# Expert blocks between the tail steps of batch 1, with the experts' weights loaded into bias ring slots

## What was changed

Batch 0's tail steps start four half steps earlier, and its last group of value products is made two chunks at a time. The experts' weights are loaded by pairs as the last ring slots come free, and the first eight rounded parts are made by ScalarE during the last value products. The own and extra blocks are laid between the tail steps of batch 1 on TensorE, ScalarE and VectorE; all copies of turned rows and most `hidden` steps go to ScalarE (blocks 1, 3, 5, 12 and 13 stay on VectorE). The gathers come ahead of GpSimd's root for PROJECT, and `rests(0)` to `rests(3)` around that for FF2. The SBUF scopes are laid out anew, so that the own weights lie on four ring slots.

```diff
-FINISH_AT = (43, 44, 46, 47, 49, 50, 51, 52, 53, 55, 57, 59, 60, 62, 65, 67)
+FINISH_AT = (39, 40, 42, 43, 45, 46, 47, 48, 49, 51, 53, 55, 56, 60, 62, 64)
-LATE_AT = {0: TURN_H3, 2: ROUTE, 5: TURN_GATES, 7: GATED_BIAS}
-TURN_ROWS_AT = {0: 1, 4: 2, 8: 3}
+ON_VECTOR = (1, 3, 5, 12, 13)
...
         with ExitStack() as scope:
+            w_hi = shared("w_hi", [P, NE, 2 * FF])
+            extras = shared("extras", [P, 4, FT * S])
+            sorted_x = shared("sorted_x", [P, 2, FT * S])
             w_own = shared("w_own", [P, NE, 2 * FF])
-            w_hi = shared("w_hi", [P, NE, 2 * FF])
-            wide = shared("wide", [P, 6, FT * S])
...
+        def chunks_of(s):
+            group, k = divmod(s - LAG, QT)
+            if group != NG // B - 1:
+                return group, range(k, k + 1) if s >= LAG else range(0)
+            return group, range(2 * k, 2 * k + 2) if 2 * k < QT else range(0)
...
-            sp.wait_ge(pv_done, QT * (NG - 1))
-            for e in range(NE):
+            for e in range(0, NE, 2):
+                sp.wait_ge(tr_done, HG * (UNITS - RING + 1 + e // 2))
                 load_expert(e)
+                load_expert(e + 1)
...
 # GpSimd
-            finish(1, PROJECT)
             pool.wait_ge(extras_ready, 1)
             pool.wait_ge(pv_done, QT * NG)
             for k in range(EXTRA):
                 gather_extra(k)
+            finish(1, PROJECT)
+            rests(0)
+            rests(1)
+            rests(2)
             finish(1, FF2)
+            rests(3)
             finish(1, TURN_H3)
-            for e in range(NE):
+            for e in range(4, NE):
                 rests(e)
...
 # ScalarE, inside the attention loop
+                if UNITS < s < UNITS + LAG:
+                    high_part(2 * (s - UNITS) - 2)
+                    high_part(2 * (s - UNITS) - 1)
...
 # TensorE
-            for step in range(TURN_CTX0, FF2 + 1):
-                finish(1, step)
+            finish(1, TURN_CTX0)
+            finish(1, TURN_CTX1)
+            keep_busy(6, bank[0])
+            finish(1, TURN_BACK)
+            keep_busy(5, bank[0])
+            finish(1, PROJECT)
             turn_rows(0)
             up_block(0)
             up_block(1)
-            for i in range(BLOCKS):
-                if i + 2 < BLOCKS:
-                    up_block(i + 2)
-                down_block(i)
...
+            turn_rows(1)
+            up_block(2)
+            down_block(0)
+            down_block(1)
+            finish(1, TURN_H)
+            up_block(3)
+            for step in (FF1_0, FF1_1, FF1_2, FF1_3):
+                finish(1, step)
+            down_block(2)
+            up_block(4)
+            finish(1, FF2)
+            turn_rows(2)
+            up_block(5)
+            down_block(3)
+            up_block(6)
+            down_block(4)
+            down_block(5)
+            finish(1, TURN_H3)
+            up_block(7)
+            down_block(6)
+            up_block(8)
+            down_block(7)
+            finish(1, ROUTE)
+            up_block(9)
+            turn_rows(3)
+            down_block(8)
...
+            up_block(13)
+            down_block(12)
+            finish(1, GATED_BIAS)
+            up_block(14)
+            layer1(0, 0)
+            down_block(13)
+            layer1(0, 1)
+            down_block(14)
+            layer1(0, 2)
```

More of the change, by code:

```diff
@@ L186, in build @@
         with ExitStack() as scope:
+            w_hi = shared("w_hi", [P, NE, 2 * FF])
+            extras = shared("extras", [P, 4, FT * S])
+            sorted_x = shared("sorted_x", [P, 2, FT * S])
             w_own = shared("w_own", [P, NE, 2 * FF])
-            w_hi = shared("w_hi", [P, NE, 2 * FF])
-            wide = shared("wide", [P, 6, FT * S])
             h3_parts = shared("h3_parts", [P, 2, S])
         with ExitStack() as scope:
-            w_rest = shared("w_rest", [P, NE, 2 * FF])
             shared("kept_for_w_hi", [P, NE, 2 * FF])
             parts_of_hid = [shared(f"hid{c}_{n}", [P, FT, S]) for c in range(2) for n in range(3)]
-        w_extra = wide[:, 0:4, :].rearrange("p n s -> p (n s)")[:, 0:EXTRA * EW].rearrange("p (k w) -> p k w", k=EXTRA)
-        x_turned = wide[:, 4, 0:SLOTS]
-        ys = wide[:, 5, 0:SLOTS].rearrange("p (i d) -> p i d", d=D)
+            w_rest = shared("w_rest", [P, NE, 2 * FF])
+        w_extra = extras[:, :, :].rearrange("p n s -> p (n s)")[:, 0:EXTRA * EW].rearrange("p (k w) -> p k w", k=EXTRA)
+        x_turned = sorted_x[:, 0, 0:SLOTS]
+        ys = sorted_x[:, 1, 0:SLOTS].rearrange("p (i d) -> p i d", d=D)
         def hid_part(c, n):
@@ L255, in build @@
                              "extras_ready", "y_added"))
-        scattered, x_copied_act, x_copied_dve, mixed_out, mixed_in, rows_turned = (
-            sem(n) for n in ("scattered", "x_copied_act", "x_copied_dve", "mixed_out", "mixed_in", "rows_turned"))
+        scattered, x_copied, mixed_out, mixed_in, rows_turned = (
+            sem(n) for n in ("scattered", "x_copied", "mixed_out", "mixed_in", "rows_turned"))
         gates_written, h3_hi, h3_ready, y_copied, y_turned, w_hi_ready, w_ready, up_done_e, hid_gated, hid_hi_ready = (
@@ L287, in ff1_bank, with hidden_ready @@
         def ff1_bank(b, f):
-            return bank[7] if b and f % 2 else aux[b]
-        def ff2_bank(b):
-            return bank[4] if b else aux[b]
+            return bank[4] if b and f % 2 else aux[b]
         def down_bank(i):
             return bank[7] if i % 2 else bank[3]
+        def hidden_ready(i):
+            on_vector = sum(n <= i for n in ON_VECTOR)
+            return (hid_dve, on_vector) if i in ON_VECTOR else (hid_act, i + 1 - on_vector)
+        def chunks_of(s):
[3 more added lines that the diff above has]
+            return group, range(2 * k, 2 * k + 2) if 2 * k < QT else range(0)
         block = ctx.enter_context(nc.Block())
@@ L324, in seeded_by_vector @@
             if j == 2:
-                return unit % 2 == 1 if unit < UNITS // B else 2 * unit >= FINISH_AT[TURN_H]
+                return unit % 2 == 1 if unit < UNITS // B else FINISH_AT[FF1_3] <= 2 * unit < FINISH_AT[TOKENS]
             return j == 0
@@ L714, in finish, with high_part @@
                                    ).then_inc(tokens_copied, 1)
+            def high_part(n):
+                e, cols = n // 2, slice(FF * (n % 2), FF * (n % 2) + FF)
+                act.wait_ge(experts_in[e], 16)
+                if n == 0:
+                    act.wait_ge(pv_done, QT * (NG - 1))
+                act.activation(rounded(w_hi[:, e, cols]), w_own[:, e, cols], ACT.Copy).then_inc(w_hi_ready, 1)
             for j in range(HG):
@@ L719, in _ @@
             for s in range(UNITS + LAG + 1):
-                if s % QT == 1 and s >= 2 * QT:
+                if s % QT == 1 and s >= 2 * QT and s // QT - 2 != NG // B - 1:
                     copy_ctx(s // QT - 2)
+                if s == QT * (NG // B) + 3:
+                    copy_ctx(NG // B - 1)
                 for j in range(HG):
@@ L741, in copy_turned @@
                 n = min(QT, BLOCKS - QT * g) * P
-                act.activation(x_turned[:, g * S:g * S + n], bank[6][:, 0:n], ACT.Copy).then_inc(x_copied_act, 1)
+                act.activation(x_turned[:, g * S:g * S + n], bank[6][:, 0:n], ACT.Copy).then_inc(x_copied, 1)
             def hidden(i):
@@ L758, in copy_rows @@
                 act.activation(ys[:, i, :], down_bank(i)[:, 0:D], ACT.Copy).then_inc(ys_ready, 1)
[L760 to L766, removed]
             def high_tokens():
@@ L770, in high_tokens, with high_hidden @@
                 act.activation(rounded(h3_parts[:, 0, :]), h3_t[:, tokens(1)], ACT.Copy).then_inc(h3_hi, 1)
[L772 to L775, removed]
-                finish(1, step)
-            copy_turned(0)
-            hidden(0)
-            for i in range(BLOCKS):
[L780 to L791, removed]
+            def high_hidden(e):
                 for f in range(FT):
@@ L795, in _ @@
                                    ).then_inc(hid_hi_ready, 1)
+            finish(1, TURN_BACK)
+            copy_turned(0)
+            hidden(0)
+            copy_turned(1)
+            hidden(2)
+            copy_rows(0)
+            copy_rows(1)
+            for step in (TURN_H, FF1_0, FF1_1, FF1_2, FF1_3):
+                finish(1, step)
+            copy_rows(2)
+            hidden(4)
+            copy_turned(2)
+            copy_rows(3)
+            hidden(6)
+            copy_rows(4)
+            copy_rows(5)
+            finish(1, TURN_H3)
+            high_part(8)
+            hidden(7)
+            copy_rows(6)
+            high_part(9)
+            hidden(8)
+            copy_rows(7)
+            finish(1, ROUTE)
+            hidden(9)
+            copy_turned(3)
+            copy_rows(8)
+            high_part(10)
+            hidden(10)
+            copy_rows(9)
+            high_part(11)
+            hidden(11)
+            copy_rows(10)
+            high_tokens()
+            high_part(12)
```

(86 more changed lines are left out.)

## What the kernel has to compute

```python
# attention, 16 heads of 8
x = _ln(src) * (1.0 + scale) + shift
scores = einsum('bhqd,bhkd->bhqk', q / sqrt(8), k) + attention_bias      # bias: 2 x 16 x 512 x 512
scores = where(src_mask, -inf, scores)
ctx = einsum('bhqk,bhkd->bhqd', softmax(scores), v)
x = x + (ctx @ Wo + bo)
h = _ln(x) * g2 + beta2
x = x + _gelu2(h @ W1 + b1) @ W2 + b2
# experts
h = _ln(x) * ln_g + ln_b
h = (h - h.mean(1)) * rsqrt(h.var(1) + 1e-8) * gamma + beta
probs = softmax(h @ router_w); gates, idx = top_k(probs, 2); gates /= gates.sum(-1)
hid = relu(einsum('nd,edf->nef', h, exp_w1) + exp_b1)
y = einsum('ned,ne->nd', einsum('nef,efd->ned', hid, exp_w2) + exp_b2, combine)
out = x + y
```

## Where the time went without the edit

| | before |
|---|---|
| time, median of 3 runs (lowest to highest) | 337.57 us (336.79 to 340.47) |
| time of the profiled execution | 339.12 us |
| span of the profiled execution | 337.3 us |
| TensorE busy | 288.0 us (85%) |
| VectorE busy | 249.3 us (74%) |
| ScalarE busy | 193.0 us (57%) |
| GpSimd busy | 160.5 us (48%) |
| chain that ended last, by engine | PE 39%, DVE 36%, issue 10%, POOL 6%, DMA 4%, ACT 3% |

### Profiler output for the unedited kernel

The page is one execution under the profiler, slowest core; times in us unless marked ns, Lnnn a source line. Parts: engine busy times, 40 slices in busy tenths (PEclk is TensorE's granted clock), DMA queues, the critical chain, the costliest instruction groups (busy, mean ns, idle before and its releaser), DMA issues.

```text
span 337.3 us, 5363 instructions
## 1 busy us (share of the span) xinstructions
PE 288.0 (85%) x1773; PEld 195.7 (58%) x1773; DVE 249.3 (74%) x700; ACT 193.0 (57%) x382; POOL 160.5 (48%) x231
## 2 busy tenths in 40 slices
PE   4898657899999999997997959873975999999994
PEld 1475435555445555663464535562575989788873
DVE  3788958999988888668959875223465844799993
ACT  0711567999899999576955724010650547553551
POOL 4776006676766776346434535506333356881000
PEclk9955995999999999997998987967896799999999
DMA  5994748999898999873430000993900118110101
GB/s 204 346 387 149 248 146 287 307 368 296 303 283 290 309 294 306 298 252 124 133 118 1 2 0 16 354 309 107 333 0 0 33 33 266 54 42 8 31 0 33
DMA packets 36695, 59.64 MB, mean 177 GB/s; under 512 B 2219, under 2 KB 14484, under 8 KB 36668
## 3 DMA queue, kind: packets, MB, share of 16 engines
q1 hardware_dynamic: 34812, 54.47, 48.3%
q0 software_dynamic: 1520, 4.73, 4.2%
q10 hardware_dynamic: 336, 0.09, 0.1%
HBM read 52.06 MB, written 7.23 MB: 176 GB/s over the span
## 4 chain that ended last, share of the span: by engine, by line
PE 39%; DVE 36%; issue 10%; POOL 6%; DMA 4%; ACT 3%; SPq 1%; ACTq 0%; DVEq 0%; POOLq 0%
PE bank L905 13%; DVE ring L1278 7%; DVE hid L1508 6%; PE bank L916 6%; DVE hid L1516 4%; PE bank L895 4%; PE bank L1063 3%; DVE zn L1180 3%; PE bank L1052 3%; PE bank L958 2%; POOL sorted_rows L536 2%; DVE bank L1269 2%; PE bank L964 2%; DVE stats L1165 2%; POOL probs L508 2%
## 5 line engine op out<-in xcount | busy, mean ns | idle before, releaser
L522 POOL TENSOR_SCALAR ring<-ring,row_max 128x512 f32<-128x512 f32 x128 | 87.3, 693 | 73.6 <-DVE row_max L1278 73.6
L1278 DVE CUSTOM_DVE_ANT_0 ring<-bank,ring 128x512 f32<-128x512 f32 x128 | 82.9, 685 | 13.8 <-PE bank L895 13.3
L672 ACT ACTIVATE probs<-bank 128x512 f32<-128x512 f32 x128 | 71.4, 596 | 21.4 <-PE bank L905 20.7
L905 PE MATMUL bank<-early,ring 128*128 128x128 f32 x512 | 77.3, 296 | 4.8 <-ACT probs L672 3.4
L905 PEld LDWEIGHTS bank<-early,ring 128*128 128x128 f32 x512 | 59.5, 150 | 25.8 <-issue 12.5
L660 ACT ACTIVATE bank<-mask 128x512 f32<-128x512 uint8 x81 | 48.9, 606 | 16.7 <-DVE row_max L1278 15.8
L916 PE MATMUL bank<-probs,v_st 128*32 128x512 f32 x256 | 34.6, 618 | 0.3 <-ACT ctx_t L681 0.3
L1269 DVE TENSOR_SCALAR bank<-mask 128x512 f32<-128x512 uint8 x47 | 32.4, 688 | 1.4 <-PE bank L885 1.4
L794 ACT ACTIVATE hid<-hid 128x512 fp32r<-128x512 f32 x32 | 20.1, 632 | 20.1 <-DVE hid L1508 19.6
L895 PE MATMUL bank<-qk_st 64*128 64x512 bf16 x128 | 26.2, 407 | 4.7 <-DMA qk_st<-k_parts 2.8
L555 POOL TENSOR_TENSOR w_rest<-w_own,w_hi 128x512 fp32r<-128x512 f32 x16 | 20.2, 1270 | 18.7 <-ACT w_hi L766 18.6
(11 more groups left out here) (244 smaller groups left out, 503.4 us busy)
## 6 DMA issues: line engine op xcount, KB each, us to landing
ring<-in_bias SPq DMA_DIRECT2D x32, 1024.0 KB, 7.5
w_own<-in_experts SPq DMA_DIRECT2D x8, 512.0 KB, 8.9
qk_st<-q_parts SPq DMA_DIRECT2D x16, 128.0 KB
qk_st<-k_parts SPq DMA_DIRECT2D x16, 128.0 KB
qk_st<-gate_rows SPq DMA_DIRECT2D x8, 256.0 KB, 5.7
q_parts<-probs SPq DMA_DIRECT2D x4, 384.0 KB, 3.4
k_parts<-probs SPq DMA_DIRECT2D x4, 384.0 KB, 4.0
late<-in_late SPq DMA_DIRECT2D x1, 1020.0 KB, 7.4
```

What stands on the lines that cost most here:

```text
L522: pool.tensor_scalar(ring[:, slot, j, :], ring[:, slot, j, :], -1.0, row_max[:, n:n + 1], ALU.mult, ALU.add).then_inc(shift_done, 1)
L672: act.activation(probs[:, group % 2, j, :, qt * P:(qt + 1) * P], turned_ps[j % 2][:, :].rearrange("p (k q) -> p k q", k=QT), ACT.Exp, scal ...
L905: last = pe.transpose(turned_ps[j % 2][:, k * P:(k + 1) * P], ring[:, unit % RING, j, k * P:(k + 1) * P], ident)
L1278: dve.tensor_tensor_reduce(ring[:, slot, j, :], score_ps[j][:, :], ring[:, slot, j, :], 1.0, -3.0e38, ALU.add, ALU.max, row_max[:, n:n + 1 ...
```

## Expected

No single engine was taken to be full: batch 1's tail was a serial chain over four engines, with the blocks behind it. 337.6 - 3 - 11 = 323.6 us; predicted 323.5 us, range 316 to 330 us.

## On the chip

Change in run time: -4.1%.

The changed kernel took 327.06 us (median of 4 runs, 322.70 to 329.49), against 337.62 us of the kernel before (median of 4, 336.79 to 340.47). The ratio is 0.9587, with a 95% interval of 0.9515 to 0.9658. A second comparison of the same two kernels gave 0.9597 (0.9533 to 0.9660). A ratio here leaves out executions more than 1.5% above the fastest of their kernel, in this set 329.49 and 327.98 us, while the medians are of all of them. It is 3 to 4% faster: 13.9 us of 337.6 by the ratio, 10.6 us by the medians.

The account below looks back on a forecast made before the run.

Parts of the forecast that it names:

- Filled idle time, 11 us: Batch 1's tail, 215 to 262 us: of 14.6 us of idle TensorE time, about 11 us filled by blocks.
- The ranking of batch 0, 3 us: Ahead of batch 0's counting: two more steps after the routing win back about 3 us of TensorE's 4.12 us wait.
- The product phase only moves: Expert products from 289.94 us on, paced by VectorE: the phase should only move, not shrink.
- The other side: Batch 1's chain: gathers before GpSimd's root and blocks awaiting ScalarE copies stretch it; 341 us; slower by over 1%: 0.02.

## Review

### Why the prediction came out as it did

The prediction was 323.5 us, from 3 us at the ranking of batch 0 and 11 us of filled TensorE idle time. The measured time was 327.06 us, 0.9587 of the time before, inside the range of 316 to 330 us. That the sum came so near is in part luck: one of its terms was too large, a second was not to be found in the total, and one that counts was left out.

**The main cause is the laying of the blocks between batch 1's tail steps.** With that undone, and the early loads, the early rounded parts, the moved gathers, the fillers (products whose result nothing uses, only there to keep TensorE at work) and batch 0's earlier steps all kept, the kernel took 337.60 us, 0.9962 of the time before; with it, 0.9597. That is 3.7%, or 12.4 us of 338. Undoing it also puts back the split of the hidden values between the engines and the place of GpSimd's subtractions for four experts' weights; these two were not put back apart from the order. The subtractions cost time where the change puts them, as said below, so they don't explain the gain. Batch 1's tail is a chain that hands each step from one engine to the next; before, TensorE stood idle for 14.9 of the 69.5 us from the turning of the attention output to the expert products, and the 15 blocks of independent work came mostly behind the chain. Laid into it they left 6.2 us idle, and the stretch took 56.4 us.

**Filled idle time, 11 us: mis-sized.** The mechanism was right. The idle time of that stretch fell by 8.7 us, not 11 (by 9.4 us over the 47 us that the prediction looked at). Of this, 2.75 us went to the 11 fillers, so work that had to be done took 6.0 us of it.

**The clock: left out of the sum.** The prediction named the granted clock of 0.67 and 0.52 in two windows, but priced nothing for it. In the stretch TensorE's busy time fell from 54.6 to 50.3 us while its mean clock rose from 0.83 to 0.94; without the 2.75 us of fillers, its products fell to 47.5 us, by 7.1 us. So 6.0 and 7.1 us make up the 13.1 us by which the stretch fell in these two profiles (a slow execution of the kernel before and a fast one of the changed kernel), where 11 were forecast from filled gaps alone; the miss in the one term was covered by the one left out. In a slower execution of the changed kernel (329.49 us) the products fell by 5.2 us and the stretch by 11.5 us. The Trainium skill, in "TensorE: Matmul & The Clock Gate", section "What's actually happening", says that the clock has two levels, 1.2 and 2.4 GHz, and that activity releases the faster one. The trace agrees: with fillers alone the clock was 0.94 against 0.82 up to the last hidden state.

**A faster clock without the laying pays little.** With 47 fillers in the kernel before, and every block where it was, the products fell by 6.7 us, nearly as far as in the changed kernel, but the time only by 2.9 us (0.9915), and the stretch by 2.9 us: the chain still waited for the other engines, and idle and filler time together grew from 14.9 to 18.7 us. With the blocks behind the tail they were 17.4 us, and with the blocks laid into it 8.9 us. Of the 10.7 us between the stretches of these two kernels, 8.5 us are such gaps and 2.2 us are faster products.

**The ranking of batch 0, 3 us: right alone, not to be found in the sum.** Batch 0's part alone gave 0.9917, 2.8 us. But the change without this part took 0.9596 of the time, the same as with it. The prediction gave the counting two steps more; the wait of 4.12 us ahead of it was gone, but TensorE stood for 2.41 us just ahead of it, behind the choosing of the experts on VectorE. In one profile each of four kernels that have the part, the stretch named above starts between 213.4 and 214.0 us, and between 215.6 and 216.6 us in three that don't. Against that, one execution of the changed kernel that took 329.49 us started it at 218.97 us, and the executions of the changed kernel spread over 6.9 us (322.78 to 329.67), those of the change without this part over 2.2 us. What delays the attention in the slower of them was not found. The kernel with the blocks behind the tail, which has the part too, spread over 7.3 us; but that batch 0's part causes the spread is not shown, since the kernel before spreads as well (335.90 to 340.65 us in the last set of runs).

**The product phase only moves: right.** From the first weighted hidden value to the end of the span it took 51.2 us before (337.3 - 286.13) and 50.8 us after (321.0 - 270.19).

**The other side, a chain stretched by what the blocks save: in part real.** The prediction's rival was that the gathers ahead of GpSimd's root and the blocks ahead of the tail steps stretch the chain. Up to the last hidden state the chain took 39.0 us before, 40.8 us in the changed kernel (39.3 us in its slower execution) and 36.6 us with the blocks behind it. The gathers were not the reason: in the changed kernel they had ended by 224.6 us, and GpSimd then still waited for 2.14 us until VectorE gave it the root's input at 226.7 us. Nor were the blocks. GpSimd's subtractions for the weights' rests, which the change puts into the same places, stood beside VectorE's operations on the chain: four normalising operations took 3.02 us instead of 1.11 us, and two of one column 1.2 us each instead of 0.16 us. With those subtractions held until the hidden state was written, and every block left in its place, this part of the chain took 35.5 us and the kernel 0.9500 of the time before. Held so, they stood beside the routing, where TensorE waited for 2.69 us, so that of 5.3 us won up to the hidden state 1.85 us were left at the end of the stretch. The kernel before already paid a part of this price: its three one-column operations took 1.2 us each beside the same subtractions. The Trainium skill says, in "SBUF — State Buffer", section "Who interferes with whom", that a VectorE instruction with two inputs in SBUF contends with a GpSimd instruction that reads SBUF, and that of the two the one that issues second is held until the first is through. The trace agrees: a one-column operation with two SBUF inputs took 1.21 us, about as long as one subtraction (2.49 us for two), and the one that began after they had ended took 0.16 us.

**The early weights and parts: no gain by themselves.** The kernel that had them without the laying stood at 0.9962 (0.9926 to 0.9998), no better than batch 0's part alone (0.9917, 0.9893 to 0.9941). Why it was slower than that kernel, although it also had 11 fillers, stays open. A block can't run before its expert's weights are there, so the laying needs the early loads; that was argued from the code and not timed.

### What to carry to other kernels

Where a chain of dependent steps leaves the matrix engine idle and independent work waits behind it, lay that work into the gaps; price the gaps by the idle time of the stretch, and price what the engine's own products gain from a higher clock as a term of its own. Count filler products apart: the profile shows them as busy time, but nothing needs them. Faster products alone shorten a chain little while it waits for other engines (6.7 us of products gave 2.9 us here). Then look at what else was moved into the same stretch: work of an engine that is off the chain can hold an engine that is on it. Two savings that were each measured alone don't add up by themselves; the change with one of them undone has to be timed too.

### What the runs showed of the hardware that was not expected

A VectorE operation of one column took 1.21 us beside a GpSimd subtraction of 128x512 f32 and 0.16 us without it, and four normalising operations 3.02 us against 1.11 us. They were the same operations at the same size; what GpSimd did beside them made the difference.

47 products with no use made the kernel before 0.85% faster (0.9915, interval 0.9892 to 0.9937), with every block where it was: they took 6.74 us of TensorE, and its other products in the same stretch went from 54.6 to 47.9 us.
